# Release weight loads by LN progress, and move the y and output stores from GpSimd and SyncE to ScalarE

### Which function is being tuned?

```python
xn = _layernorm(x)                                   # x: 16 x 2048 x 1024
q, k, v = (xn @ W.T for W in (Wq, Wk, Wv))           # 16 heads of 64
scores = q k^T / 8, causal
att_t = softmax(scores where block distance is 0 or 1);  out_t = att_t @ v
att = softmax(scores)
pcs = (att * exp(index_decays)).sum(over the 64 rows of a segment)
outs = scan over 32 segments: carry * mega + pcs;    w = outs / (outs.sum(-1) + 1e-5)
kv = einsum('bhrs,bshd,bshe->brhde', w, k, v);       out_lin = q kv
y = sigmoid(terrace_mix) * out_t + (1 - sigmoid(terrace_mix)) * out_lin
s = y @ Wc.T
g = silu(down(silu(xn @ Wg.T) * (xn @ Wu.T)))        # 3072 hidden, int weights / 127
return x + s * g
```

### Which lines change?

GpSimd waits before each of the Q and K weight loads 2 to 7 until 6 to 11 LN chunks have been normalised, and before Wv for all 16. The stores of y, two for each half of a head, move from GpSimd's program to ScalarE's, behind the copy that fills their buffer. The output stores move from SyncE to ScalarE, for the first entry between its LN operations of the second. SyncE waits for the last output matmul before it loads Wv again, and VectorE does the statistics of one LN chunk a step later.

```diff
--- before.py
+++ after.py
@@ -336,7 +336,10 @@
         for p in range(8):
             if p == 1:
                 g.wait_ge(s["x5"], 16)
+            if p >= 2:
+                g.wait_ge(s["lnx"], 4 + p)
             g.dma_start(out=self.wqk_sb[p], in_=self.wqkT[p]).then_inc(s["wp%d" % p], 16)
+        g.wait_ge(s["lnx"], NCH)
         g.dma_start(out=self.wv_sb, in_=self.wvT).then_inc(s["wv"], 16)
         for b in range(NB):
             if b > 0:
@@ -405,15 +408,6 @@
                     g.wait_ge(s["pcs"], 4 * H * (b + 1))
                     g.dma_start(out=self.wc_sb.rearrange("p (c m) -> p c m", c=8),
                                 in_=self.wcT).then_inc(s["wc"], 16)
-                if i > 0 and hs in (HS_YE[1] + 1, HS_YE[0] + 1):
-                    jp = 1 if hs == HS_YE[1] + 1 else 0
-                    m = n - 1
-                    hh = m % H
-                    g.wait_ge(s["ye"], 2 * m + (1 if jp == 1 else 2))
-                    for half in range(2):
-                        t0 = 1024 * jp + 512 * half
-                        g.dma_start(out=self.yD[b, hh // 2, 64 * (hh % 2):64 * (hh % 2) + 64, t0:t0 + 512],
-                                    in_=self.y_st[jp][64 * half:64 * half + 64, :]).then_inc(s["yo%d" % jp], 16)
                 self.pool_ffn(g, b, i, hs)
 
     def ewt_at(self, n, q):
@@ -475,6 +469,7 @@
                 self.sp_xn(sy, 0, 0)
             else:
                 self.sp_out(sy, b - 1)
+                sy.wait_ge(s["s"], NCH * b)
                 sy.dma_start(out=self.wv_sb, in_=self.scr_v).then_inc(s["wvr"], 16)
                 for p in range(4, 8):
                     self.sp_wqk(sy, p)
@@ -578,20 +573,12 @@
                      in_=self.yD[b].rearrange("c p m -> p c m")[:, :, 512 * q:512 * q + 512]
                      ).then_inc(s["fy%d" % (k % 2)], 16)
 
-    def sp_ostore(self, sy, b, u):
-        s = self.sem
-        lc = self.out_chunk(u)
-        sy.wait_ge(s["xo"], b * NCH + u + 1)
-        sy.dma_start(out=self.out[b, lc * 128:lc * 128 + 128, :], in_=self.xf[u % 8]).then_inc(s["fo%d" % (u % 8)], 16)
-
     def sp_out(self, sy, b):
         s = self.sem
         nxt = b + 1 if b + 1 < NB else None
         for u in range(4, 8):
             self.sp_xf(sy, b, u)
         for u in range(NCH):
-            if u > 0:
-                self.sp_ostore(sy, b, u - 1)
             if 4 <= u + 3 < NCH:
                 self.sp_gf(sy, b, u + 3)
             if u in (4, 8):
@@ -603,7 +590,6 @@
                     self.sp_wqk(sy, u // 2 - 4)
                 if u == 11:
                     self.sp_xn(sy, nxt, 0)
-        self.sp_ostore(sy, b, NCH - 1)
 
     def v_count(self, b, n, j):
 
@@ -754,12 +740,27 @@
         ch = Chain(a, s["aself"])
         self.act_setup(a)
         for b in range(NB):
-            for lc in range(8):
-                self.act_xt(a, b, lc)
+            if b == 0:
+                for lc in range(8):
+                    self.act_xt(a, b, lc)
+            else:
+                for u in range(NCH + 2):
+                    if u < NCH and u % 2 == 0:
+                        self.act_xt(a, b, u // 2)
+                    if u >= 2:
+                        self.act_ostore(a, b - 1, u - 2)
             self.act_proj(a, b)
             self.barrier(a, 2 * b)
             self.act_main(a, b)
             self.barrier(a, 2 * b + 1)
+        for u in range(NCH):
+            self.act_ostore(a, NB - 1, u)
+
+    def act_ostore(self, a, b, u):
+        s = self.sem
+        lc = self.out_chunk(u)
+        a.wait_ge(s["xo"], b * NCH + u + 1)
+        a.dma_start(out=self.out[b, lc * 128:lc * 128 + 128, :], in_=self.xf[u % 8]).then_inc(s["fo%d" % (u % 8)], 16)
 
     def act_xt(self, a, b, lc):
         s = self.sem
@@ -851,6 +852,9 @@
                     self.act_factor(a, n, hs // 30)
                 if i > 0:
                     self.act_second(a, n - 1, hs)
+                    for jp in range(2):
+                        if hs == HS_YE[jp] + 1:
+                            self.act_ystore(a, b, n - 1, jp)
                 if hs not in UNIT_AT:
                     continue
                 h, sl, kind, c, part = UNIT_AT[hs]
@@ -935,6 +939,15 @@
                     a.wait_ge(s["yo%d" % jp], 32 * m)
                 a.activation(out=self.y_st[jp], in_=self.ps_m, func=AF.Copy).then_inc(s["ye"], 1)
 
+    def act_ystore(self, a, b, m, jp):
+        s = self.sem
+        hh = m % H
+        a.wait_ge(s["ye"], 2 * m + (1 if jp == 1 else 2))
+        for half in range(2):
+            t0 = 1024 * jp + 512 * half
+            a.dma_start(out=self.yD[b, hh // 2, 64 * (hh % 2):64 * (hh % 2) + 64, t0:t0 + 512],
+                        in_=self.y_st[jp][64 * half:64 * half + 64, :]).then_inc(s["yo%d" % jp], 16)
+
     def act_ffn(self, a, b, i, hs):
         s = self.sem
         if hs % 2 == 0:
@@ -979,7 +992,7 @@
                     self.dve_out(v, ch, b - 1, lc)
                     if lc >= 3 and lc % 2 == 1:
                         self.dve_xn(v, ch, b, lc // 2 - 1)
-                    if nst < 12 and lc in (0, 1, 2, 4, 6, 8, 9, 10, 12, 14):
+                    if nst < 12 and lc in (0, 1, 2, 4, 6, 8, 9, 10, 12, 15):
                         self.dve_stats(v, ch, b, nst)
                         if nst % 4 == 3:
                             self.dve_rstd(v, ch, b, nst // 4)
```

### Where does the old version spend its time?

The page is one execution under the profiler, slowest core; times in us unless marked ns, Lnnn a source line. Parts: engine busy times, 40 slices in busy tenths (PEclk is TensorE's granted clock), DMA queues, the critical chain, the costliest instruction groups (busy, mean ns, idle before and its releaser), DMA issues.

```text
span 2665.6 us, 53716 instructions; the slowest of 8 cores (2646.1 to 2665.6 us)
## 1 busy us (share of the span) xinstructions
PE 2352.3 (88%) x17760; PEld 1008.3 (38%) x17760; DVE 1635.9 (61%) x2919; ACT 1336.8 (50%) x3235; POOL 408.6 (15%) x407
## 2 busy tenths in 40 slices
PE   2897799799999999997779979999999999999968
PEld 1443233343343334333335433334333333434323
DVE  3424588378767766883344227776786787577622
ACT  1334566366656656663103246655665666566500
POOL 1000112111111111111230001112111111111105
PEclk9998799899999999998889979999999999999978
DMA  9676996643335435425596463444434443354257
GB/s 211 193 234 136 223 223 158 159 133 122 110 111 161 133 105 165 121 71 142 197 326 223 151 167 115 128 120 148 131 102 137 131 124 110 106 157 125 62 168 268
DMA packets 167980, 407.05 MB, mean 153 GB/s; under 512 B 50976, under 2 KB 73760, under 8 KB 166048
## 3 DMA queue, kind: packets, MB, share of 16 engines
q1 hardware_dynamic: 146352, 346.97, 42.1%
q0 software_dynamic: 18480, 46.15, 9.2%
q10 hardware_dynamic: 2880, 10.49, 1.3%
HBM read 323.85 MB, written 109.05 MB: 162 GB/s over the span
## 4 chain that ended last, share of the span: by engine, by line
PE 54%; DVE 17%; issue 11%; DMA 8%; ACT 6%; SPq 1%; POOLq 1%; DVEq 1%; POOL 0%; ACTq 0%
PE ps_xy L1638 12%; PE ps_xy L1659 12%; DVE nm L1161 6%; DVE pool L1256 5%; PE ps_s L1382 5%; PE ps_xy L1382 3%; PE ps_s L1397 3%; ACT pool L878 2%; PE ps_pm L1524 2%; DMA pool<-scr_wd 2%; PE ps_s L1494 2%; DMA pool<-x 2%; PE ps_pm L1574 2%; PE ps_s L1481 2%; PE ps_s L1348 2%
## 5 line engine op out<-in xcount | busy, mean ns | idle before, releaser
L1638 PE MATMUL ps_xy<-pool 128*128 128x512 bf16 x3072 | 793.9, 382 | 33.8 <-DVE pool L1271 21.9
L889 ACT ACTIVATE pool<-ps_s,nm 128x1024 bf16<-128x1024 f32 (+4 forms) x480 | 478.6, 997 | 417.9 <-DVE nm L1161 414.5
L1161 DVE TENSOR_REDUCE nm<-ps_s 128x1 f32<-128x1024 f32 (+4 forms) x480 | 510.9, 1064 | 167.0 <-PE ps_s L1499 148.9
L1659 PE MATMUL ps_xy<-pool 128*128 128x512 bf16 x1536 | 385.3, 391 | 54.7 <-DMA pool<-scr_wd 28.1
L1256 DVE TENSOR_TENSOR pool<-pool 128x1024 bf16<-128x1024 bf16 (+8 forms) x768 | 365.0, 519 | 27.9 <-PE ps_pm L1577 23.4
L1638 PEld LDWEIGHTS ps_xy<-pool 128*128 128x128 bf16 x3072 | 247.1, 98 | 348.6 <-issue 145.6
L430 POOL TENSOR_TENSOR pool<-pool,rt 128x768 bf16<-128x768 bf16 x128 | 190.7, 1504 | 1009.1 <-DVE rt L1212 1008.9
L878 ACT ACTIVATE pool<-ps_s,nm 128x192 bf16<-128x192 f32 x512 | 208.5, 419 | 198.1 <-DVE nm L1151 195.2
L1271 DVE SCALAR_TENSOR_TENSOR pool<-pool,ps_xy 128x512 f32<-128x512 f32 x192 | 132.1, 688 | 168.3 <-ACT pool L947 160.3
L1494 PE MATMUL ps_s<-pool 64*128 64x512 bf16 (+3 forms) x928 | 190.2, 373 | 41.1 <-ACT pool L878 34.1
L1659 PEld LDWEIGHTS ps_xy<-pool 128*128 128x128 bf16 x1536 | 136.3, 100 | 235.7 <-issue 108.4
(11 more groups left out here) (126 smaller groups left out, 2802.1 us busy)
## 6 DMA issues: line engine op xcount, KB each, us to landing
pool<-scr_gu SPq DMA_DIRECT2D x168, 512.0 KB, 3.6
pool<-scr_wd SPq DMA_DIRECT2D x56, 768.0 KB, 7.9
pool<-x SPq DMA_DIRECT2D x44, 512.0 KB, 9.3
pool<-qD SPq DMA_DIRECT2D x64, 256.0 KB, 5.9
pool<-kD SPq DMA_DIRECT2D x64, 256.0 KB, 6.7
pool<-qtD SPq DMA_DIRECT2D x64, 256.0 KB, 8.0
out<-pool SPq DMA_DIRECT2D x32, 512.0 KB, 9.9
pool<-wguT POOLq DMA_DIRECT2D x24, 512.0 KB, 9.6
```

What stands on the lines that cost most here:

```text
L889: a.activation(out=self.E[:, e0:e0 + w], in_=self.ring[sl][:, 0:w], func=AF.Exp, bias=self.nm[hp][:, j:j + 1], accum_out=self.acc[hp][:, j ...
L1161: ch.did(v.tensor_reduce(out=self.nm[n % 2][:, j:j + 1], in_=self.ring[sl][:, 0:w], axis=AXX, op=ALU.max, negate=True), s["mx"], NPC * n + ...
L1638: mm = t.matmul(ps, self.wgu[U % NWG][:, 1024 * part + 128 * dc:1024 * part + 128 * dc + 128], self.xb[:, 512 * dc:512 * dc + 512], start= ...
L1659: mm = t.matmul(ps, self.h[:, 512 * hc + 128 * tc:512 * hc + 128 * tc + 128], self.wd[:, 512 * hc:512 * hc + 512], start=hc == 0, stop=hc ...
```

### How long did it take before?

| | |
|---|---|
| three timed runs | 2667.87, 2677.39 (median), 2847.72 us |
| the profiled execution | 2667.17 us, span 2665.6 us, granted clock 0.956 |
| busy share of the span | PE 88%, DVE 61%, ACT 50%, POOL 15% |
| PE busy in 0 to 80 us | 24.10 us, DMA share 0.92, clock 0.87 |
| PE busy in 80 to 160 and 160 to 240 us | 79.40 and 80.00 us, DMA share 0.66 and 0.68 |
| PE busy in 300 to 1330 us (main loop, first entry) | 924.40 us |
| PE busy in 1340 to 1390 us (output stage, LN of the second entry) | 30.99 us, DMA share 1.01 |
| PE busy in 1540 to 2500 us (main loop, second entry) | 889.26 us |
| PE busy in 2600 to 2665 us (last output stage) | 53.41 us |
| ScalarE's wait before its exponentials of L889 for VectorE's maxima | 414.5 us over the whole program |
| one x load issued by ScalarE (L779) | 0.334 us of its queue |

### What did the forecast say?

The prediction took TensorE to bound the main loops, leaving its idle time at the start, batch change and end to win. Start, drains, output stages and ScalarE: 2672 - 20 - 10 - 12 + 7 = 2637 us, range 2610 to 2662.

### Did it help?

Run time went down by 0.72%.

The changed kernel took 2654.30 us (median of 6 runs, lowest 2648.41). In one of these runs, and in four of the six of the kernel before, the program was in a second, slower state, and they are left out of the comparison: the other five have a median of 2653.38 us, the two that are left of the kernel before (2667.87 and 2677.39) one of 2672.63 us. The ratio is 0.9928, 95% interval 0.9900 to 0.9956: 0.7% or 19 us faster, 12 to 27 us by the interval. The prediction had 2637 us.

What follows compares the result with a forecast made beforehand.

Steps and rivals of the forecast that it cites:

- middle output stage: Output stage between the batch entries: with stores out of SyncE's queue the loads go out earlier, minus 8 us.
- The start: Before the second projection pair: gated weight loads leave fewer competitors, so two x loads shorten to some 12 and about 10 us; minus 20 us.
- ScalarE's issues: Main loops: four y stores a head cost ScalarE about 1 us per pair, 64 pairs; a tenth counted, plus 7 us.
- the DMA engines had room for the loads put off: Start, after the gain: TensorE busy all the time to 240 us at a DMA share of two thirds, leaving room.
- The drains: After GpSimd's last store, twice: last g store stands some 2.5 us earlier, drain 3 to 8 us shorter; 5 each, minus 10.
- The way to a slower kernel: Main loops: every pair holds up the exponentials and TensorE's score slots, 77 us, only the start won: 2729 us.
- The last output stage: Output stage at the end: the last y load goes out earlier without stores in SyncE's queue, minus 4 us.

### Why was the prediction right at the start and wrong in the middle?

The kernel became 0.7% faster (ratio 0.9928, 0.9900 to 0.9956). The forecast was a gain of 35 us, 1.3%; the time measured, 2654.3 us, is inside the forecast range of 2610 to 2662, but the gain, 19 us, is about half of the forecast. The step that failed most is the middle output stage: moving the stores off SyncE was to win 8 us there and lost 6.5. The start follows, where the gates on the weight loads were to win 20 us and won 13.6. A smaller error goes the other way: 7 us were counted for ScalarE's issues and nothing was measured, so that part of the nearness of the sum is luck.

**Main cause: the gates on the weight loads.** With the gates alone taken out of the changed kernel it took 2668.45 us, ratio 0.9991 (0.9978 to 1.0003): the whole gain was gone, and the first main loop began at 250.7 us as in the kernel before, against 236.8. Before, 8 Q and K weight loads and Wv were in flight beside the x chunks of LN, and one x load took 28.68 us; with the gates the longest on this core took 13.89. The second projection pair, which stands behind the transposes of chunk 8, began at 55.2 us instead of 73.6 (medians of the eight cores). The gates are not the only cause: the y stores off GpSimd are worth 7.9 us in the two gaps, and with them alone put back the kernel took 2668.03 us, ratio 0.9997 (0.9962 to 1.0032). The two together are more than the gain, because the middle stage gives 6.5 us back.

**The start: right mechanism, minus 20 forecast, minus 13.6 measured.** The gain up to the second pair came as forecast (18.4 us). The step that failed was that the DMA engines had room for the loads put off, read from a mean share of two thirds between 80 and 240 us. The loads put off fell on the first q and k stores at 57 us, where the engines of the changed kernel were full (DMA share 1.03 from 40 to 80 us). TensorE does not wait for those stores themselves, but the buffers that it fills through VectorE do. Before, a k store landed in 4.9 us (75 to 96 us), after in 17.2 (56 to 77 us), while weight loads held half of the engines' time. The DMA view of the changed kernel and then of the kernel before, issues with KB each and median us to landing:

```profile
q0 software_dynamic: 448, 1.58, 51.2%
...
kD<-pool SPq DMA_DIRECT2D x2, 256.0 KB, 17.2
```

```profile
kD<-pool SPq DMA_DIRECT2D x3, 256.0 KB, 4.9
```

The first k store, issued at 57.11 us, landed 19.41 us later; VectorE could only then refill the buffer behind it, and TensorE stood idle for VectorE's copy. In brackets the idle time before the matmuls (core 5 of the changed kernel):

```profile
79.12 1.44 PE L1395 MATMUL ps_s<-pool 128*128 128x512 bf16 x3 [7.12 <-DVE pool L1103]
```

So the projections after the second pair took 176.0 instead of 171.3 us. Releasing weights 5 to 7 two chunks later brought that to 172.6 and the main loop's start to 231.2 us (six cores), 2 to 3 us below the best of the other kernels whose start is that of the changed one (174.8 and 233.9). The slow stores are shown; how much of the 4.7 us they cost is known only to that degree. It was not Wv, as I had thought at first: with seven eighths of Wv's load left out the main loop began at 237.2 us, as in the changed kernel.

**The middle output stage: minus 8 forecast, plus 6.5 measured.** This is the largest error, 14.5 us. The forecast saw 13.24 us in which SyncE's queue stood in an output store, took it for time to win and discounted it only because the DMA engines were full, without asking behind what the stores would stand on ScalarE. There they follow its LN operations in program order. The timelines of the changed kernel (core 5): GpSimd finishes the seventh output chunk, ScalarE waits for VectorE's LN statistics, and only then issues the stores, and SyncE's x load waits for them to land. Brackets hold the idle time before an instruction:

```profile
1319.28 2.35 POOL L363 TENSOR_TENSOR pool<-pool 128x1024 f32<-128x1024 f32 x1 [1.11 <-DVE pool L1313]
```

```profile
1337.99 0.21 ACT L771 ACTIVATE pool<-pool 128x4 f32<-128x4 f32 x1 [25.36 <-DVE pool L1066]
...
1339.40 1.10 ACTq L763 DMA_DIRECT2D out<-pool  x2
```

```profile
1347.57 0.33 SPq L549 DMA_DIRECT2D pool<-x  x1
...
1348.59 0.40 SPq L559 DMA_DIRECT2D pool<-gD  x1
1349.09 0.44 SPq L549 DMA_DIRECT2D pool<-x  x1
1349.62 0.43 SPq L559 DMA_DIRECT2D pool<-gD  x1
...
1351.27 0.63 SPq L559 DMA_DIRECT2D pool<-gD  x1
```

A chunk ready at 1319.28 + 2.35 = 1321.63 us was stored at 1339.40, 17.8 us late. With the stores of this stage back on SyncE the seventh store went out 0.07 us after its chunk was ready (core 1):

```profile
1319.63 2.35 POOL L363 TENSOR_TENSOR pool<-pool 128x1024 f32<-128x1024 f32 x1 [1.10 <-DVE pool L1316]
```

```profile
1322.05 0.34 SPq L580 DMA_DIRECT2D out<-pool  x1
```

In the changed kernel the next x load waited for the landing at 1347.57, and behind it the last three g loads went out in one burst within 3 us, with the DMA engines full (share 1.04 from 1348 to 1376 us); the last took 24.29 us. TensorE's waits in this stage, changed kernel and then kernel before:

```profile
PE ps_s L1395 <- DVE pool L1087: 16.6, 1, 16.6
...
PE ps_xy L1361 <- DMA pool<-yD: 6.4, 1, 6.4
PE ps_pm L1347 <- DVE pool L1087: 4.5, 1, 4.5
```

```profile
PE ps_s L1348 <- DMA pool<-yD: 9.6, 1, 9.6
PE ps_s L1382 <- DVE pool L1074: 9.5, 1, 9.5
```

The wait ahead of the first projection grew from 9.5 to 16.6 us and one of 4.5 us inside LN was added, while the wait for y fell from 9.6 to 6.4. With the stores on SyncE the stage took 90.5 us (89.7 to 91.4 on the eight cores, in the changed kernel 93.9 to 97.4); with the stores left on ScalarE and the weight loads held back it took 94.0, against 94.8. That the issuer is the cause is shown; that it works through ScalarE's order is read from the timelines, and no kernel was run that only reorders ScalarE. The remaining 2.2 us against the 88.3 of the kernel before stay open (a later LN statistic and the extra wait before Wv are left in all these kernels).

**The drains: minus 10 forecast, minus 7.9 measured.** The gaps between main loop and first output matmul fell from 13.8 and 13.5 to 10.7 and 8.7 us, and with the y stores alone back on GpSimd they were 13.6 and 13.6. The forecast had the drain shortened by 5 us each time, because the last g store stands some 2.5 us ahead of the last y store. It became 1.0 and 3.0 us shorter (medians of the eight cores, 8.72 to 7.77 and 8.64 to 5.62) and began 2.2 us sooner after the last feed-forward matmul (core 5). The step holds in kind and was counted 2 us too high.

**ScalarE in the main loops: plus 7 forecast, nothing measured.** With the y stores on ScalarE the main loops take 1024.8 and 1001.5 us, with them alone put back on GpSimd 1030.8 and 1002.9 (the first loop varies by 7 us between kernels that execute the same loop, so this is no gain either). The forecast reckoned about 1 us of issues per pair of stores, and they take 1.1 (0.55 each). ScalarE's exponentials wait 410.3 us for VectorE's maxima (414.5 before), and the issues disappear in that. The way to a slower kernel that the forecast named, every pair of stores holding up the exponentials for 77 us in all, did not open.

**The last output stage: minus 4 forecast, plus 0.8 measured.** The last y load is issued 36.6 us after the first output matmul, before 37.4. It stands behind an x load that waits for the landing of an output store, and moving the issue hardly shortened that landing (10.65 us in the chain of waits, 11.60 before).

The sum of the terms by what they measured, on the medians: -13.6 - 7.9 + 6.5 + 0.8 and -2.4 in main loops and second projections, -16.6 us.

### What carries over to other kernels?

Here, holding back loads that were not needed yet sped up those that were, but the mean DMA share of the stage that must take them says little: look at what is issued in the very microseconds into which they now fall, and which buffers wait for its landing. Before moving stores to another engine's queue, lay that engine's waits beside the times at which the stores become ready; here a store behind a 25 us wait did more harm than one in a full queue, since its buffer was to be filled again. Where a stage is cut by its own first and last instruction on every core, gains and losses of 5 us can be told apart that the time of the program hides; but compare the same stage of kernels that leave it alone first. Here the output stages repeated within 1 to 2 us, the start and the main loops only within 5 to 7.

### What did the runs show of the hardware that I had not expected?

GpSimd's drain lasts until the DMA that it issued last has landed, and somewhat longer. At the first barrier of the kernel before it took 0.80 us, 115 us after the last issue. In the changed kernel it begins there 10 us after the issue of Wv's load, and ends 0.4 to 0.5 us after that load lands, on every core. With seven eighths of that load left out, so that it had landed before the drain began, the drain took 0.80 us. Wv's load and the drain on core 5 of the changed kernel, then with the load cut (ns, start us, and us to landing):

```profile
L343 POOL DMA_DIRECT2D pool<-wvT x1: 528/528/528, 112.0 to 112.0; - x1
...
DMA to landing us min/median/max: 18.3/18.3/18.3
...
L295 POOLq DRAIN  x1: 8755/8755/8755, 122.0 to 122.0; - x1
```

```profile
L345 POOL DMA_DIRECT2D pool<-wvT x1: 528/528/528, 109.3 to 109.3; - x1
...
DMA to landing us min/median/max: 7.2/7.2/7.2
...
L295 POOLq DRAIN  x1: 801/801/801, 119.2 to 119.2; - x1
```

Behind the last g store of the changed kernel it took 6.9 to 9.2 us in the first gap, always 2.7 to 2.8 us more than the store took to land (4.2 to 6.4), and 5.4 to 6.9 us in the second, 1.4 more (4.0 to 5.5). Behind the last y stores of the kernel before it took 8.6 to 8.7 us on nearly every core, although these landed in about 3 us (medians). What sets that length no run here shows.

The instruction that issues a DMA from GpSimd says nothing of the transfer: 0.53 us for each weight load, which landed 10.4 to 17.5 us later. The Trainium skill, page "Perfetto Trace Analysis", section "DMA Instruction — SWDGE (GPSIMD)", says that the profiler's end there is the end of descriptor generation and not of the movement; by these rows the trace agrees.
